# Gated cross-attention and routed feed-forward: the first reads and weight splits, VectorE's share and the last output products rearranged

## What was changed

The first x tiles are read ahead of the weights on the SyncE queue, and ctx of batch 0 goes to `prob`, so that it doesn't wait for the tile of x. Wq and Wk are read and split in two parts (128 columns for the first four heads, then the rest), Wo in four, some of them during batch 0. The first head's stacks are filled as soon as q, and then k, are there. Output products go over the feature tiles in the outer loop and wait for the last group of heads only before their last three of twelve matmuls; in the closing pass the first nine matmuls of two products stand ahead of the rest. For seven of the 32 pairs of batch 15 VectorE copies the second bank of `psT`.

```diff
+        PRODUCTS_AT_END = {7: [("wo", 0, 0, 0, ALL - 3), ("wo", 1, 1, 0, ALL - 3), ("wo", 0, 0, ALL - 3, ALL)],
+                           8: [("wo", 1, 1, ALL - 3, ALL)], 14: [("wo", 2, 2, 0, 8)], 15: [("wo", 2, 2, 8, ALL), ("wo", 3, 0, 0, ALL)]}
         READ_LATER = {("q", 1): 2, ("v", 0): 1}
...
+        SHARED = ()
+        SHARED_LAST = (19, 20, 22, 23, 24, 26, 32)
...
+        first, rest = slice(0, P), slice(P, D)
+        every = [slice(None)] * 3
+        wq_raw, wk_raw, wv_raw, wo_raw = (pT[:, k] for k in range(4))
+        PARTS = {"q0": (wq, wq_raw, (*every[:2], first)), "k0": (wk, wk_raw, (*every[:2], first)), "v": (wv, wv_raw, tuple(every)),
+                 "q": (wq, wq_raw, (*every[:2], rest)), "k": (wk, wk_raw, (*every[:2], rest)),
+                 **{f"wo{t}": (wo, wo_raw, (every[0], t, every[2])) for t in range(DT)}}
+        N_PART = {part: n + 1 for n, part in enumerate(PARTS)}
+        UPPER_AT = {22: "k0", 25: "v", 27: "q"}
+        LOWER_AT = {16: "q0", 24: "k0", 28: "v", 29: "q"}
+        WO_AT = {1: "wo0", 2: "wo1", 3: "wo2", 4: "wo3"}
...
+        def shared(n, h, pair):
+            last_batch = isinstance(n, int) and n == NB - 1
+            return 2 * h + pair + 1 in (SHARED_LAST if last_batch else SHARED)
+        def second_kept(n, h, pair):
+            return n * len(SHARED) + sum(shared(n, *divmod(p, 2)) for p in range(2 * h + pair + 1))
...
+        def came(loaded, first_loaded, n, t):
+            return (first_loaded[t], 16) if isinstance(n, int) and n == 0 else (loaded[t], 16 * n)
...
-            for k, w in enumerate((Wq, Wk, Wv, Wo)):
-                if k == 1:
-                    sp.wait_ge(x_loaded[TT - 3], 16)
-                if k == 2:
-                    sp.wait_ge(ctx_loaded[TT - 1], 16)
-                sp.dma_start(pT[:, k], w.rearrange("(t p) n -> p t n", p=P)).then_inc(w_in[k], 16)
+            def raw(part, w, dst, cols):
+                sp.dma_start(dst[:, :, cols], w.rearrange("(t p) n -> p t n", p=P)[:, :, cols]).then_inc(part_in[part], 16)
+            for t in range(TT):
+                sp.dma_start(tile[:, t], x[0, t * P:(t + 1) * P]).then_inc(x_first[t], 16)
+            raw("q0", Wq, wq_raw, first)
+            for t in range(TT):
+                sp.dma_start(prob[:, t], ctx_in[0, t * P:(t + 1) * P]).then_inc(ctx_first[t], 16)
+            raw("k0", Wk, wk_raw, first)
+            raw("v", Wv, wv_raw, slice(0, D))
+            raw("q", Wq, wq_raw, rest)
+            def stack_rows(stack, from_halves, order, j):
+                for b in range(BLK):
+                    sp.dma_start(stack[b * HD:(b + 1) * HD, j].bitcast(F32),
+                                 from_halves[order[b]][j * HD:(j + 1) * HD].bitcast(F32)).then_inc(stacked[j], 16)
+            def first_heads():
+                sp.wait_ge(qk_evac, n_qk(0, 0, 0))
+                stack_rows(q_stack, q_st, Q_HALF, 0)
+                sp.wait_ge(qk_evac, n_qk(0, 0, 1))
+                stack_rows(k_stack, k_st, K_HALF, 0)
...
+                if not cur and nxt:
+                    first_heads()
+                for j in range(0 if cur else 1, G) if nxt else ():
...
+            def late_loads():
+                pool.wait_ge(ctx_first[TT - 1], 16)
                 pool.dma_start(mask8, mask[0, 0].rearrange("(t p) k -> p t k", p=P)).then_inc(mask_loaded, 16)
+                pool.wait_ge(part_in["v"], 16)
+                pool.dma_start(wk_raw[:, :, rest], Wk.rearrange("(t p) n -> p t n", p=P)[:, :, rest]).then_inc(part_in["k"], 16)
+                pool.wait_ge(part_in["q"], 16)
+                pool.dma_start(wo_raw[:], Wo.rearrange("(t p) n -> p t n", p=P)).then_inc(part_in["wo"], 16)
...
             def transposes(n, h, pair):
                 wait(pe, exp_done, n_tile(n, h, 2 * pair + 1))
                 wait(pe, t_evac, n_pair(n, h, pair) - 1)
+                if SHARED or isinstance(n, int):
+                    wait(pe, t_evac_second, second_kept(n, *divmod(2 * h + pair - 1, 2)) if h or pair else n * len(SHARED))
...
-            def product(out, lhs, rhs, part):
+            def product(out, lhs, rhs, part, last_tile=None):
                 pairs = [(a(t), b(t)) for a, b in three_products(lhs, rhs) for t in range(DT)]
+                if last_tile is not None:
+                    pairs = [(a(t), b(t)) for t in range(DT) for a, b in three_products(lhs, rhs)]
                 for m in range(*part):
+                    if last_tile is not None and m == 3 * (DT - 1):
+                        wait(pe, *last_tile)
                     mm = nc.tensor.matmul(out[:], *pairs[m], start=(m == 0), stop=(m == len(pairs) - 1))
                 return mm
...
-                        wait(pe, a_done, n_group(n, NG - 1))
-                    mm = product(out, feature(aT, k), whole(wo), part)
+                        wait(pe, a_done, n_group(n, NG - 2))
+                    mm = product(out, feature(aT, k), whole(wo), part, (a_done, n_group(n, NG - 1)))
...
+                    src = prob if kind == "ct" and isinstance(n, int) and n == 0 else tile
                     for t in range(DT):
-                        mm = nc.tensor.transpose(out[:, t * P:(t + 1) * P], tile[:, k, t * P:(t + 1) * P], ident[:])
+                        mm = nc.tensor.transpose(out[:, t * P:(t + 1) * P], src[:, k, t * P:(t + 1) * P], ident[:])
...
+                    products = PRODUCTS.get(slot, [])
+                    if not cur and not nxt:
+                        products = PRODUCTS_AT_END.get(slot, [])
+                    for kind, k, b, *part in products:
                         n = batch_of(kind, k, slot, i, prev, cur, nxt)
+                        if (kind, k) == ("q", 1) and not cur:
+                            n = None
+                        if (kind, k) == ("q", 1) and cur and not prev and part[0] == 4:
+                            part = [0, part[1]]
+                            last[2] = (qk_evac, n_qk(0, 0, 0))
                         if n is not None:
-                            if not cur and nxt and kind in ("q", "k", "v"):
-                                pe.wait_ge(w_split, "qkv".index(kind) + 1)
+                            if not prev and kind in ("q", "k", "v"):
+                                part_of = kind if kind == "v" or k or slot < 24 else kind + "0"
+                                pe.wait_ge(w_split, N_PART[part_of])
...
+            def upper(part):
+                w, raw, where = PARTS[part]
+                act.wait_ge(part_in[part[:2] if part in WO_AT.values() else part], 16)
+                nc.scalar.activation(w[0][where], raw[where], ACT.Copy).then_inc(w_hi, 1)
+            upper("q0")
...
+                if shared(n, h, pair):
+                    out = pT[:, j, :, 2 * pair * P:(2 * pair + 1) * P]
+                    nc.scalar.activation(out, psT[:, 0].rearrange("p (k c) -> p k c", k=TT), ACT.Copy).then_inc(t_evac, 1)
+                    return
...
-                    upper(2)
-                    upper(3)
+                    upper("k")
...
-                    if slot == WEIGHTS_AT and not cur and nxt:
-                        upper(1)
+                    if not cur and nxt and slot in UPPER_AT:
+                        upper(UPPER_AT[slot])
+                    if not cur and nxt and slot == 24:
+                        act.wait_ge(consts_in, 16 * 5)
+                        nc.scalar.activation(gate[:, 1:2], gate[:, 0:1], ACT.Tanh).then_inc(gate_ready, 1)
+                    if cur and not prev and slot in WO_AT:
+                        upper(WO_AT[slot])
...
+            def lower(part):
+                w, raw, where = PARTS[part]
+                dve.wait_ge(w_hi, N_PART[part])
+                nc.vector.tensor_tensor(w[1][where], raw[where], w[0].bitcast(F32)[where], ALU.subtract).then_inc(w_split, 1)
...
+            def keep_second(n, h, pair):
+                g, j = h // G, h % G
+                wait(dve, t_full, n_pair(n, h, pair))
+                if j == 0 and pair == 0:
+                    wait(dve, av_full, n_group(n, g) - 1)
+                out = pT[:, j, :, (2 * pair + 1) * P:(2 * pair + 2) * P]
+                nc.vector.tensor_copy(out, psT[:, 1].rearrange("p (k c) -> p k c", k=TT)).then_inc(t_evac_second, 1)
...
+                    if cur and slot and shared(i, *divmod(slot - 1, 2)):
+                        keep_second(i, *divmod(slot - 1, 2))
+                    if prev and slot == 0 and shared(i - 1, H - 1, 1):
+                        keep_second(i - 1, H - 1, 1)
...
+                    if not cur and nxt and slot in LOWER_AT:
+                        lower(LOWER_AT[slot])
+                    if cur and not prev and slot == 0:
+                        lower("k")
+                    if cur and not prev and slot == 3:
+                        dve.wait_ge(gate_ready, 1)
+                        nc.vector.tensor_scalar(bo_row[:], bo_row[:], gate[:, 1:2], None, ALU.mult).then_inc(bo_ready, 1)
```

(50 more changed lines are left out.)

## What the kernel has to compute

```python
def attention(queries, keys, values, mask, Wq, bq, Wk, bk, Wv, bv, Wo, bo):      # H = 16 heads of 32
    q = split_heads(queries @ Wq + bq)
    k = split_heads(keys @ Wk + bk)
    v = split_heads(values @ Wv + bv)
    scores = jnp.einsum('bhqd,bhkd->bhqk', q, k) / jnp.sqrt(jnp.float32(HD))
    scores = jnp.where(mask, jnp.float32(-1e15), scores)
    attn = jax.nn.softmax(scores, axis=-1)
    ctx = jnp.einsum('bhqk,bhkd->bhqd', attn, v)
    return ctx.transpose(0, 2, 1, 3).reshape(b, sq, d) @ Wo + bo
...
x = x + jnp.tanh(g_xattn[0]) * attention(layernorm(x), ctx, ctx, mask, ...)      # x, ctx: (16, 512, 512) f32
x = x + jnp.tanh(g_ffn[0]) * routed_feed_forward(layernorm(x), ...)              # one of 8 experts for each batch
```

## Baseline

| | us |
|---|---|
| median of 3 runs (lowest to highest) | 2823.58 (2819.82 to 2833.01) |
| the profiled execution's own time | 2822.23 |
| span of its trace | 2820.7 |
| PE (TensorE) busy | 2705.9 (96% of the span) |
| ACT (ScalarE) busy | 2012.6 (71%) |
| DVE (VectorE) busy | 1781.7 (63%) |
| PE busy in 0 to 45 us (opening pass) | 20.50 of 45 |
| PE busy in 45 to 155 us (mostly batch 0) | 100.27 of 110 |
| PE busy in 1610 to 1720 us (in the loop) | 106.83 of 110 |
| PE busy in 1830 to 1900 us (end of batch 15 and closing pass) | 56.62 of 70, granted clock 0.83 |

### Profiler output for the unedited kernel

How to read it: one execution, slowest core, us unless ns; L and a number is a source line. 1 busy time by engine, 2 the same in 40 slices (tenths; PEclk the granted TensorE clock), 3 DMA queues, 4 the chain that set the end, 5 groups by cost and what they waited for, 6 DMA issues and landing times.

```text
span 2820.7 us, 51002 instructions
## 1 busy us (share of the span) xinstructions
PE 2705.9 (96%) x15264; PEld 2103.6 (75%) x15264; DVE 1781.7 (63%) x3836; ACT 2012.6 (71%) x3477; POOL 370.9 (13%) x487
## 2 busy tenths in 40 slices
PE   6899999999999999999999999989999999999999
PEld 5676777777767777677777776757888888888887
DVE  5666656666566665666656656576666675676663
ACT  5878778787787787877878878775556565665553
POOL 1011111111111111111111111021100011001100
PEclk9999999999999999999999999989999999999999
DMA  5233323333233332333333324242233322322231
GB/s 158 71 89 103 102 81 97 97 95 103 67 108 90 98 96 79 111 90 91 94 97 96 104 70 114 78 137 102 90 128 115 115 89 100 138 104 104 89 139 41
DMA packets 139064, 280.13 MB, mean 99 GB/s; under 512 B 37248, under 2 KB 37248, under 8 KB 138816
## 3 DMA queue, kind: packets, MB, share of 16 engines
q1 hardware_dynamic: 116688, 206.78, 24.1%
q0 software_dynamic: 22256, 72.12, 8.3%
HBM read 144.55 MB, written 33.55 MB: 63 GB/s over the span
## 4 chain that ended last, share of the span: by engine, by line
PE 84%; DVE 5%; issue 4%; ACT 3%; DMA 2%; SPq 2%; DVEq 0%; POOL 0%; ACTq 0%; POOLq 0%
PE f_lin L898 30%; PE a_lin L386 22%; PE a_psT L357 13%; PE a_psC L368 8%; PE a_psS L349 7%; DMA a_k_stack<-a_k_st_lo 2%; DVE a_prob L539 2%; ACT a_pT L480 1%; PE a_lin L378 1%; ACT a_prob L471 1%; PE a_lin L422 1%; SPq L230 1%; PE f_lin L905 1%; DVE a_k_st_lo L547 1%; SPq L231 1%
## 5 line engine op out<-in xcount | busy, mean ns | idle before, releaser
L539 DVE CUSTOM_DVE_ANT_0 a_prob<-a_psS,a_maskb 128x512 f32<-128x512 f32 x1024 | 666.4, 688 | 662.8 <-PE a_psS L349 633.4
L471 ACT ACTIVATE a_prob<-a_prob,a_nbias 128x512 f32<-128x512 f32 x1024 | 732.0, 717 | 111.5 <-DVE a_nbias L539 96.9
L480 ACT ACTIVATE a_pT<-a_psT 128x1024 f32<-128x1024 f32 x512 | 523.8, 1023 | 108.7 <-PE a_psT L357 104.6
L357 PE MATMUL a_psT<-a_ident,a_prob 128*128 128x128 f32 x4096 | 542.3, 276 | 56.2 <-ACT a_pT L480 54.6
L357 PEld LDWEIGHTS a_psT<-a_ident,a_prob 128*128 128x128 f32 x4096 | 470.1, 142 | 135.4 <-ACT a_pT L480 72.9
L349 PE MATMUL a_psS<-a_k_stack,a_q_stack 96*128 96x512 f32 x1024 | 373.1, 442 | 19.4 <-DMA a_k_stack<-a_k_st_lo 11.9
L368 PE MATMUL a_psC<-a_pT,a_v 128*32 128x512 f32 x2048 | 236.9, 603 | 6.1 <-ACT a_pT L480 6.1
L898 PE MATMUL f_lin<-f_hT_hi,f_w_hi 128*128 128x512 f32 x512 | 203.6, 398 | 0.6 <-issue 0.6
L898 PE MATMUL f_lin<-f_hT_lo,f_w_hi 128*128 128x512 f32 x512 | 199.5, 390 | 0.0
L898 PE MATMUL f_lin<-f_hT_hi,f_w_lo 128*128 128x512 f32 x512 | 199.5, 390 | 0.0
L898 PE MATMUL f_lin<-f_xnT_hi,f_w_lo 128*128 128x512 f32 x512 | 199.3, 389 | 0.0
(11 more groups left out here) (152 smaller groups left out, 4616.2 us busy)
## 6 DMA issues: line engine op xcount, KB each, us to landing
f_raw<-in_L_ffn_W SPq DMA_DIRECT2D x128, 512.0 KB, 5.7
a_q_stack<-a_q_st_hi SPq DMA_DIRECT2D x512, 64.0 KB, 2.0
a_k_stack<-a_k_st_hi SPq DMA_DIRECT2D x512, 64.0 KB, 2.0
a_tile<-in_x POOLq DMA_DIRECT2D x96, 256.0 KB, 4.1
a_tile<-in_ctx POOLq DMA_DIRECT2D x64, 256.0 KB, 3.0
a_q_stack<-a_q_st_lo SPq DMA_DIRECT2D x256, 64.0 KB, 2.0
a_k_stack<-a_k_st_lo SPq DMA_DIRECT2D x256, 64.0 KB, 2.0
f_base<-x SPq DMA_DIRECT2D x16, 1024.0 KB, 5.7
```

Of the source, the lines that this page charges most:

```text
L357: mm = nc.tensor.transpose(psT[:, qt % 2, kt * P:(kt + 1) * P], prob[:, qt, kt * P:(kt + 1) * P], ident[:])
L471: nc.scalar.activation(prob[:, qt], prob[:, qt], ACT.Exp, bias=nbias[:, h % 2, qt:qt + 1], scale=-1.0, accum_out=rsum[:, qt, h:h + 1]).the ...
L480: nc.scalar.activation(out, psT[:].rearrange("p q (k c) -> p q k c", k=TT), ACT.Copy).then_inc(t_evac, 1)
L539: nc.vector.tensor_tensor_reduce(prob[:, qt], psS[:, qt % 2], maskb[:, qt], -SCALE, 3e38, ALU.add, ALU.min, nbias[:, h % 2, qt:qt + 1]).th ...
```

## Timing with the edit

The kernel needs nearly the same time, 0.33% less.

The changed kernel takes 2817.12 us (median of 20 runs, 2811.81 to 2825.07), against 2826.1 us before, measured beside it (20 runs, 2815.73 to 2838.37). The ratio is 0.9967, with a 95% interval of 0.9953 to 0.9982: about 9 us, or 0.33%, faster. The profiled execution of the changed kernel took 2824.16 us and has a span of 2822.6 us, 2 us longer than the profile before, because TensorE's granted clock fell in more batches of its loop: in nine of the batches 1 to 14, in three of them before (0.988 over the span, 0.992 before).

The account below looks back on a forecast made before the run. The prediction took TensorE to bound the loop, with gains where it stands idle: 9.5 (opening) + 3 (end of batch 15) + 2 (closing pass) - 1 (extra wait) = 13.5 us, so 2810 us, range 2802 to 2818.

Parts of the forecast that it names:

- the two terms at the end: End of batch 15 and closing pass: halved copy gives 3 us, filling a wait with matmuls gives 2 us.
- The opening, 9.5 us: Before the first scores: earlier x, no ctx wait, smaller Wk split, fewer matmuls; net of batch 0 about 9.5 us.
- moved matmuls: Opening: four matmuls of the next q leave the stretch before the first scores, some 1 us; batch 0 pays it back.
- the statistics of x: Opening, VectorE: with x first in the queue, its tiles in by 5 us and statistics about 5 us earlier.
- The wait for ctx (2.99 us) goes: Opening: ctx lands in another buffer while x is being transposed, removing a wait of 2.99 us.
- The smaller first split of Wk: Opening, VectorE: the 2.29 us split shrinks to a quarter ahead of the first k, about 1.7 us less.
- Batch 0 paying back, 2 us: Batch 0: makes the moved q matmuls, some 1 us, and takes late splits of Wk and Wo, 1 us.
- The end of batch 15, 3 us: End of batch 15: halving ScalarE's copy gives about 0.5 us for each of seven pairs, 3 us of 3.5.
- the ring of transposes (1.96 us) and copy (1.03 us): End of batch 15: transposes and ScalarE's copy set the pace, since the next transposes need both banks empty.
- The closing pass, 2 us: Closing pass: eighteen matmuls fill the 2.9 us wait for the last group's remainder; VectorE's splits give part back: 2 us.
- The loop, 1 us: Loop: the extra wait inside each output product costs at most a microsecond in all, an estimate.
- the strongest way to a slower kernel: Loop: the new wait breaks the matmul stream, 56 products lose 23 us, ending near 2833 us; over 0.5% slower: 0.05.

Follow-up runs that it names:

- the new end alone: Against the kernel before, only VectorE's share in batch 15 and the new order of the output products; 2827.8 us, ratio 1.0002.

## Review

### Why the prediction was partly right

The prediction gave 2810 us, in a range of 2802 to 2818, as 9.5 us from the opening, 3 from the end of batch 15, 2 from the closing pass, less 1 for an extra wait in the loop. The kernel took 2817.12 us against 2826.1, a gain of 9 us and not 13.5, and the main cause is the opening alone: with nothing but the opening's part of the change (reads, weight splits, and the q product and head stacks moved with them) the kernel took 2816.36 us against 2825.48 (ratio 0.9967, as for the whole change); with nothing but VectorE's share and the new order of output products it took 2827.8 us (ratio 1.0002, 0.9978 to 1.0026). The range held the result because it was wide enough for the two terms at the end to fail.

Much of the scatter between runs is the clock, so I also put a straight line through each kernel's runs, time against granted clock. This estimate, good to about 1 us, gives at a clock of 0.992: 2823.6 us before (33 runs, and again in 19 on another chip), 2816.9 for the changed kernel, 2815.9 with the opening alone, 2822.5 with the share and the new order of output products alone; and for the changed kernel with Wq and Wk read and split in one piece 2823.1, with these and the split of Wq behind x 2819.1, with ctx read through the tile of x 2817.1. So at one clock the change is worth about 7 us, and the end adds nothing that shows.

**The opening, 9.5 us: near in sum, not in its parts, which is partly luck.** First scores came 10.3 us earlier, batch 1 started 8.2 us earlier, and the time fell by 9 us. The forecast's own terms (5, 2.99 and 1.7 us, 1 us for moved matmuls, less 1 us for these and 1 for late splits in batch 0) add up to 8.7 us, not 9.5. Of the parts, the statistics of x, forecast to start about 5 us earlier, gave 3.3 us: x landed at 6.96 us, not at 5. "The wait for ctx (2.99 us) goes" misread the chain: 2.99 us is how long the transfer took, and in the kernel before TensorE sat idle for only 0.22 us until the first of these tiles (start us, us, engine, line, operation, in brackets the idle time before it and what ended it):

```profile
20.18 0.64 PE L422 MATMUL a_lin<-a_ident,a_tile 128*128 128x128 f32 x4 [0.22 <-DMA a_tile<-in_ctx]
```

The rest lay behind the transposes of x. So with ctx read into the tile of x as before, first scores moved only from 34.03 to 34.83 us, and the time did not grow (2816.44 us). The smaller first split of Wk, put at 1.7 us, was right for VectorE (0.68 instead of 2.29 us), but ScalarE's part of it stood on the chain as well (0.62 instead of 1.81 us), and the forecast had no term for that.

Read off the two timelines, the 10.3 us are 2.7 ahead of the first q product (x earlier), 4.6 from there to the end of the k product (2.8 of them the split of Wk on both engines, 1.3 the clock, as twenty matmuls took 4.68 instead of 5.96 us), 1.1 before the last product, since ScalarE splits Wv earlier, and 1.9 in the last product (1.05 for four matmuls fewer, the rest the clock). The forecast had no term for the clock either, nor for Wv.

The parts are not independent. With Wq and Wk undivided, and even with the split of Wq put behind x, first scores came 3.9 us later than in the changed kernel, as both splits then run at 2.28 us each on VectorE between the tiles of x and ctx. And in the order that VectorE's program has (split of Wq, then normalisation), undivided weights cost nearly all of the gain: 2825.13 us, ratio 0.9991, first scores at 42.32 us. So where the split of Wq stands ahead of x, the new order of the reads needs its small first part. Divided weights with the old order of the reads were not run.

Reads asked for together also land later: the 1 MB of Wq landed in 5.07 us before, beside x, and in 10.46 us when x, ctx, Wk and Wv were asked for in one go. By the Trainium skill's page "DMA: Bandwidth & Descriptors", section "Issuing engines are not separate DMA queues", transfers share the same 16 DMA engines and interleave whichever engine issues them; the landing times here, 5.07 us against 10.46 us, agree with that, though no run tells sharing from standing behind x in one queue.

**Batch 0 paying back, 2 us (moved matmuls and late splits): too much, by an estimate.** At full granted clock batch 0 took 104.53 us with both in it, in the kernel with the opening alone. Before, it took 105.49 us at a clock of 0.98, with one fall of the clock in it, and in the loop such a fall costs about 1.7 us; without it some 103.8 us would be left. So batch 0 pays back about 0.7 us.

**The end of batch 15, 3 us: the step that failed first.** I read the ring of transposes (1.96 us) and copy (1.03 us) as bound by the copy. With half the copy on VectorE, PE's wait for the copies fell from 9.2 to 3.4 us, but 5.5 us for the exponentials and 2.1 us of issue came in its place. The transposes need the exponentials too, these need VectorE's maxima, and VectorE had the copy put among them, at 4.9 us of its time for 3.0 us of ScalarE's. Taking the share out of the changed kernel left it at 2816.16 us, no longer than with it. The 1.96 us were taken while the clock stood at its lower level, as this row of the kernel before shows (start:end and length in us, busy time of PE, its weight loads, DVE, ACT and POOL with counts, granted clock, DMA share, GB/s):

```profile
1840.00:1845.00 5.00, 4.65 (x19) 3.96 (x19) 3.15 (x8) 3.69 (x10) 3.24 (x4) 0.50 0.95 279
```

At full clock the same eight transposes took 1.06 us in batch 0.

**The closing pass, 2 us: failed as well.** The 2.9 us wait was filled: from the end of the last values product to the first feed-forward product it took 11.6 instead of 14.7 us. The feed-forward phase gave all of it back, not "part of it": up to the first product of its batch 1 it then took 64.1 instead of 61.0 us (the new end alone against the old end), so that both stretches together took 75.7 us either way. PE now waits for VectorE's last output tile (1.5 us) and longer for the hidden activations (2.1 instead of 1.0 us), which hang on VectorE's splits. The chain from the end of attention runs over VectorE's splits and GpSimd and did not get shorter: up to the feed-forward phase's product f_psR, which waits for it, it took 45.65 us with the new end alone and 45.77 us before. That this chain sets the stretch is read from the traces; no run here took work from it to prove it.

**The loop, 1 us: nothing that shows.** In the two profiles the batches 2 to 14 that ran at full granted clock took 114.23 us on average after (four) and 114.35 us before (ten), so the extra wait in each output product, the strongest way to a slower kernel, costs nothing that shows. For that way I had put a stall at the price of one matmul, 0.41 us, and this was the price at a low clock too: twenty matmuls at full clock took 4.68 us, 0.23 each. Nor do the runs show a lower clock for it: its mean was 0.9916 in 20 runs of the changed kernel and 0.9915 in 33 runs of the one before.

### What to carry to other kernels

A transfer on the chain of waits is not yet a wait: look at the idle time of the engine that takes its data, here 0.22 us against 2.99. An idle engine at a hand-over between phases was worth nothing to fill here, because the engines that its next work waits for got done no sooner: follow the chain to the next point where the slowest engine gives out work, and count the gain there, not at the gap. When a ring runs over three engines, shortening one leg may only show who is next; look whether the helper engine is one of the others, and at which clock the legs were measured. At the start of a kernel, look at the order of the reads and the order of each engine's program together: here a split that waited for a large read, ahead of work whose data had landed, cost 4.4 us of first scores (42.32 against 37.93 us).

### What the runs showed of the hardware

TensorE's granted clock fell in some batches of the loop and not in others with the same program. Three batches in the loop of the changed kernel, and two of the kernel before (start:end and length in us, busy time of PE, its weight loads, DVE, ACT and POOL with counts, granted clock, DMA share, GB/s):

```profile
1067.28:1183.36 116.08, 111.55 (x691) 84.31 (x690) 72.56 (x187) 90.78 (x181) 15.73 (x23) 0.99 0.34 93
1183.36:1297.04 113.68, 109.99 (x692) 82.89 (x690) 72.35 (x187) 90.31 (x181) 15.73 (x23) 1.00 0.35 95
1297.04:1411.37 114.33, 109.97 (x691) 82.97 (x689) 72.55 (x187) 90.42 (x181) 15.72 (x23) 1.00 0.34 94
```

```profile
838.73:954.66 115.93, 111.55 (x691) 84.39 (x689) 72.44 (x187) 90.75 (x181) 15.72 (x23) 0.99 0.33 93
1068.83:1183.26 114.43, 109.97 (x692) 82.97 (x690) 72.46 (x187) 90.53 (x181) 15.72 (x23) 1.00 0.34 94
```

A batch with the fall takes about 1.7 us more (116.08 against 114.33). Inside the first of these batches, in stretches of 5 us around the fall:

```profile
1145.00:1150.00 5.00, 4.42 (x37) 3.90 (x34) 3.73 (x10) 5.00 (x12) 1.07 (x2) 1.00 0.40 118
1150.00:1155.00 5.00, 3.34 (x25) 2.49 (x23) 4.71 (x11) 5.00 (x11) 1.61 (x3) 1.00 0.77 218
1155.00:1160.00 5.00, 4.32 (x18) 3.68 (x19) 3.25 (x8) 3.78 (x9) 0.00 (x0) 0.66 0.60 160
```

TensorE was busy for 3.34 of 5 us, waiting for ScalarE's copies, and then ran partly at the lower of its two levels, 1.2 instead of 2.4 GHz (mean 0.66). The next batch has the same waits for the copies (2.7 us in each) and no fall. It also lacks a wait of 0.7 us for k_stack's transfer, which stands at the fall in the first; but that does not decide it, as in the kernel before the last batch of the loop waited 1.14 us there and had no fall, and the one from 838.73 us waited 0.70 us and had one. Six kernels of this study with one and the same loop program took from 1609.1 to 1624.3 us from the first scores of batch 1 to those of batch 15 in their profiles, a spread of 15 us, more than the whole change is worth. By the Trainium skill's page "TensorE: Matmul & The Clock Gate", Part 1, "The HAM clock gate", the clock is either half or full depending on how busy the array was of late; the two levels agree with the rows (1.00 here, and 0.50 from 1840 to 1845 us in the kernel before), and why one batch falls and the next does not is left open here. A gain of 9 us in 2826 can't be seen in single executions: it took 20 runs of each kernel, and stretches of the trace with equal clock.
